# Down bias in the first expert loop, a merge in another order of rounds, expert choice in two groups

## The chip, the cores and the metric

The kernel runs on one NeuronCore of a Trainium2 chip. The metric is the device time of one execution in microseconds, less is better. TensorE (PE) multiplies, VectorE (DVE), ScalarE (ACT) and GpSimd (POOL) do elementwise work, GpSimd also issues the indirect DMAs, and SyncE (SP) issues the plain ones. Each engine takes its own instructions in the order in which they are written and waits at semaphores for the others.

## What is computed

Two layers over x of 16 x 128 tokens of width 256, in float32. Each layer adds a gated attention-like block and a gated mixture of 32 experts:

```python
x = x + jnp.tanh(g_xattn[0]) * _L0_xattn_ref(_layernorm(x), ...)   # long convolution with the context
x = x + jnp.tanh(g_ffn[0]) * _L0_ffn_ref(_layernorm(x), ...)       # 32 experts, 4 of them for each token
x = x + jnp.tanh(g_xattn[1]) * _L1_xattn_ref(_layernorm(x), ctx_2048, mask_BxS2_bk0)
x = x + jnp.tanh(g_ffn[1]) * _L1_ffn_ref(_layernorm(x), ...)       # 32 experts, up to 8, a threshold of 0.8
```

The first mixture takes the four highest logits (with a bias), a softmax over them, and for each chosen expert `outs = ((up + 1) * glu) @ w_down + b_down[gid]`. That last term is the down bias; it enters the sum over the four experts with the token's weight. The second attention is a softmax over the masked context of the same batch, and the second mixture chooses by probabilities.

## The kernel before

The kernel is written engine by engine; each engine's block lists its instructions in order and there is no scheduler. It runs in seven stages. First the convolution, 16 tiles of 128 tokens. Then `prepare(0)`: layer norm, router logits, choice of experts, and the tables that sort tokens by expert. Then `experts(0)`, a loop of 40 steps (one step is two tiles of 128 sorted rows). Then the merge. Then `prepare(1)`, `experts(1)` and the end, which adds two accumulators and stores.

**The choice in `prepare(0)`.** TensorE turns the normalised tiles two by two (`all_transposes`), ScalarE and VectorE copy the turned rows by turns (VectorE the odd pairs, L1351), and TensorE multiplies them with the router (L962). When all logits are there, VectorE runs `parameters()`, adds the bias, takes the eight highest of every tile (`v.max`, L1375), replaces them (L1397) and makes the mask of chosen experts (L1400). TensorE meanwhile runs `keep_warm(7)`, seven matmuls of constants whose result nobody reads, and then multiplies the mask (L973).

**The first loop.** In step v GpSimd gathers the rows of step v-1 (`gather`, L582) and scatters the results of step v-6 into `y_table` in device memory (L595). TensorE finds rows (L1018), turns x (L1027), multiplies gate and up of step v-4 (bias through a one-hot `sel` in fp32r, L1050, then L1052), turns h (L1060) and multiplies down of step v-6 (L1074); VectorE weighs that (L1557). The down bias is not added here.

**The merge.** It works on eight pairs of batches, q = 0 to 7, in rounds w. `pairs(w, (f, lag), ...)` calls f for pair w - lag if there is one. The listing of these calls is what sets each engine's order:

```python
GpSimd:  pairs(w, (sum_rows(2), -1), (sum_rows(1), -1), (scales(1), 0), (scales(2), 2), (sum_rows(0), -1))
VectorE: pairs(w, (add_rows, 0), (add_readout, 2), (mask_scores, 1))
ScalarE: pairs(w, (turned_attn, 2), (first, 1), (turned_route, 3), (turned_x, 1), (second, 2), (exponent, 1))
TensorE: pairs(w, (turn_attn, 2), (turn_route, 3), (readout, 2), (turn_x, 1), (route, 3), (scores, 1), (bias, -1))
```

For one pair, SyncE loads the four rows of each token from `y_table`; GpSimd adds them in three additions (`sum_rows`, L629); TensorE multiplies the weights with the down bias (`bias`, L1122); VectorE adds both to x (`add_rows`, L1596 and L1599) and takes mean and variance (L1605, L1608); GpSimd makes the scales of the layer norm (`scales(1)`, L637 to L640); ScalarE normalises (`first`, L835); TensorE turns x (`turn_x`, L1131), ScalarE copies it (L842), TensorE multiplies it with the context (`scores`, L1141); VectorE masks the scores (`mask_scores`, L1635 to L1641); ScalarE takes the exponential (`exponent`, L848); TensorE turns it (`turn_attn`, L1149), ScalarE copies (`turned_attn`, L854), TensorE multiplies with the context again (`readout`, L1157); VectorE adds it and takes mean and variance (`add_readout`, L1615 to L1621, then L1605 and L1608); GpSimd makes `scales(2)`, ScalarE normalises (`second`, also L835), and TensorE turns and multiplies for the second router (`turn_route` L1166, `route` L1175). Ahead of the rounds TensorE turns the weights (L1114), ScalarE copies them (L824) and GpSimd copies the home rows (L646).

**The choice in `prepare(1)`.** When all logits are there: row maximum, exponential on ScalarE (L743), division, eight highest per tile, a chain of short operations that keeps experts up to the threshold (L1382 to L1392), replacement, mask (L1400).

## Time and profile before

| what | us |
|---|---|
| median of 3 runs | 775.36 (775.06 to 776.37) |
| the profiled execution's own time | 774.35 |
| its span | 772.6 |
| first expert loop, about | 188.7 to 410 |
| merge, from its first load to its last statistics | 410 to 499 |
| choice and tables of the second layer | 499 to 540 |
| second expert loop and end | 540 to 772.6 |
| TensorE busy in the span | 608.2 (79%) |
| GpSimd busy | 506.9 (66%) |
| VectorE busy | 506.0 (65%) |

### The profile page before, as it was taken

The page shows a single profiled execution, that of the slowest core. Times are in us where ns is not written, and L with a number is a line of the kernel's source. Part 1 is how long each engine was busy: PE and PEld are TensorE (multiplying, and loading weights), DVE is VectorE, ACT ScalarE, POOL GpSimd, SP SyncE. Part 2 cuts the span into 40 slices and gives each one's busy share as a digit, 9 for nine tenths or more (in the row PEclk, how much of TensorE's full clock was granted, in tenths as well). Part 3 has the DMA queues.
Part 4 walks back from the last instruction along what each step waited for, and adds up shares of the span by engine and source line. Part 5 has one row for each costly group of instructions (what it writes and reads, how often), then busy time and mean ns, then how long its engine had stood idle before and what let it go on. Part 6 is the DMA issues. An engine that isn't in the chain of part 4 may idle for free.

```text
span 772.6 us, 13938 instructions
## 1 busy us (share of the span) xinstructions
PE 608.2 (79%) x3096; PEld 465.4 (60%) x3097; DVE 506.0 (65%) x1523; ACT 241.1 (31%) x785; POOL 506.9 (66%) x497
## 2 busy tenths in 40 slices
PE   4989999676877788787774776677999999999920
PEld 1444554643766666666652555534799888888820
DVE  5999998596777877878851566266556555555212
ACT  4441120140533334334321454302343333333200
POOL 5889996043677777777764986102468888888750
PEclk9999999898999999999986599568999999999985
DMA  8990003553232322222327933741244444444448
GB/s 280 398 382 0 1 10 154 152 147 79 76 103 76 96 74 82 82 83 90 96 84 297 401 138 126 243 112 38 63 76 77 79 81 80 72 78 74 74 45 326
DMA packets 49522, 96.98 MB, mean 126 GB/s; under 512 B 16964, under 2 KB 38085, under 8 KB 47184
## 3 DMA queue, kind: packets, MB, share of 16 engines
q1 hardware_dynamic: 30256, 62.35, 23.2%
q0 software_dynamic: 19200, 34.21, 20.1%
q8 instruction: 14, 0.23, 0.1%
q14 instruction: 20, 0.16, 0.1%
q10 hardware_dynamic: 32, 0.02, 0.0%
HBM read 71.65 MB, written 32.01 MB: 134 GB/s over the span
## 4 chain that ended last, share of the span: by engine, by line
DVE 25%; PE 19%; issue 19%; POOL 14%; DMA 13%; DVEq 5%; ACT 3%; SPq 1%; POOLq 0%; ACTq 0%
DMA acc<-X,idx_y 5%; PE bank L1043 4%; DVE scratch L1557 3%; DVEq L302 2%; POOL X L582 2%; DMA X<-table,idx_x 2%; POOL fold L514 2%; PE bank L1069 2%; POOL acc L598 2%; DVE xn L1508 2%; DVE found L1511 2%; POOL X L507 2%; PE bank L1052 2%; DVE vT L1535 1%; DMA wts<-y_table 1%
## 5 line engine op out<-in xcount | busy, mean ns | idle before, releaser
L598 POOL DMA_INDIRECT acc<-X,idx_y x60 | 95.5, 1592 | 25.1 <-issue 13.1
L582 POOL DMA_INDIRECT scratch<-table,idx_x x80 | 83.7, 1046 | 32.4 <-issue 22.1
L595 POOL DMA_INDIRECT y_table<-scratch,idx_y x80 | 80.6, 1008 | 28.0 <-issue 16.5
L902 PE MATMUL bank<-scratch,toep 128*128 128x512 f32 x192 | 88.7, 608 | 5.2 <-POOL scratch L498 2.5
L1043 PE MATMUL bank<-wts,scratch 128*128 x480 | 85.0, 330 | 2.2 <-issue 1.6
L1052 PE MATMUL bank<-wts,scratch 128*128 x320 | 81.9, 384 | 0.0
L582 POOL DMA_INDIRECT X<-table,idx_x x60 | 62.8, 1046 | 28.7 <-issue 14.9
L1043 PEld LDWEIGHTS bank<-wts,scratch 128*128 128x128 f32 x480 | 77.3, 190 | 7.0 <-issue 6.9
L902 PEld LDWEIGHTS bank<-scratch,toep 128*128 128x128 f32 x192 | 34.9, 193 | 48.3 <-issue 34.0
L1052 PEld LDWEIGHTS bank<-wts,scratch 128*128 128x128 f32 x320 | 55.9, 193 | 5.6
L1069 PE MATMUL bank<-wts,scratch 96*128 x240 | 56.7, 379 | 0.2 <-issue 0.2
L1018 PE MATMUL bank<-big,toep 128*128 x160 | 27.9, 297 | 28.3 <-DVE scratch L1516 18.3
L788 ACT ACTIVATE vT<-fold 128x256 f32<-128x256 f32 x40 | 16.7, 416 | 106.2 <-DVE fold L1525 106.2
L1557 DVE TENSOR_SCALAR X<-bank,X 128x256 f32<-128x256 f32 x60 | 26.3, 480 | 34.1 <-PE bank L1069 34.1
L1018 PEld LDWEIGHTS bank<-big,toep 128*128 128x128 f32 x160 | 21.2, 189 | 43.1 <-issue 43.0
L1069 PEld LDWEIGHTS bank<-wts,scratch 96*128 96x128 f32 x240 | 43.2, 190 | 5.2 <-issue 0.4
L776 ACT ACTIVATE X<-X (+1 forms) x120 | 24.6, 205 | 68.8 <-DMA X<-table,idx_x 67.1
L1497 DVE TENSOR_SCALAR toep<-iota_f,base,starts 16x128 f32<-16x128 f32 x80 | 26.5, 391 | 27.3 <-issue 27.3
L1074 PE MATMUL bank<-wts,mixed 128*128 x160 | 42.3, 389 | 0.0
L1298 DVE TENSOR_TENSOR prod<-bank,cols 128x512 f32<-128x512 f32 x64 | 40.9, 679 | 0.3 <-PE bank L902 0.3
L1013 PEld LDWEIGHTS bank<-big,scratch 128*128 128x128 f32 x240 | 32.1, 196 | 11.0 <-issue 9.8
L1013 PE MATMUL bank<-big,scratch 128*128 x240 | 33.2, 282 | 6.4 <-DVE scratch L1492 5.2
(258 smaller groups left out, 1353.5 us busy)
## 6 DMA issues: line engine op xcount, KB each, us to landing
wts<-in_experts SPq DMA_DIRECT2D x4, 3072.0 KB, 20.5
wts<-in_experts SPq DMA_DIRECT2D x4, 2560.0 KB, 9.4
wts<-y_table SPq DMA_DIRECT2D x8, 1024.0 KB, 13.0
table<-big SPq DMA_DIRECT2D x8, 512.0 KB, 3.1
cols<-in_ctx_cols SPq DMA_DIRECT2D x4, 512.0 KB, 8.4
big<-in_ctx_rows SPq DMA_DIRECT2D x4, 512.0 KB, 9.3
wts<-rev SPq DMA_DIRECT2D x4, 512.0 KB, 10.2
acc<-no_row SPq DMA_DIRECT2D x1, 2048.0 KB
```

The costliest lines, as they stand in the source:

```text
L582: g.indirect_dma_start(out=xt[:, p, t, :], out_offset=None, in_=table[m], in_offset=bass.IndirectOffsetOnAxis(ap=idx_x[:, p, t:t + 1], axi ...
L595: g.indirect_dma_start(out=y_table, out_offset=to, in_=y[:, p, t, :], in_offset=None, bounds_check=end, oob_is_err=False).then_inc(s[f"sc{ ...
L598: g.indirect_dma_start(out=acc[t], out_offset=to, in_=y[:, p, t, :], in_offset=None, bounds_check=end, oob_is_err=False, compute_op=ALU.add)\
L902: mm = t_.matmul(bank[n][:, :], toep[:, p, (lh - k) * P:(lh - k + 1) * P], kv[:, p, k, half * 512:(half + 1) * 512], start=(k == 0), stop= ...
L1013: mm = t_.matmul(bank[1][:, t * WT:(t + 1) * WT], marks_2[:, p, t, u, :], big[:, ds(e[n] * WT, WT)], start=(u == 0), stop=(u == 1))
L1018: mm = t_.matmul(bank[1][:, t * WT:(t + 1) * WT], marks[:, p, t, :], big[:, ds(e[t] * WT, WT)], start=True, stop=True)
L1043: mm = t_.matmul(bank[2 + p][:, t * 2 * P:t * 2 * P + 2 * I], xT_2[:, p, t * KB + k, u, :], wts[:, ds(e[n] * width + k * 2 * I, 2 * I)], s ...
L1052: mm = t_.matmul(dst, xT[:, p, (t * KB + k) * P:(t * KB + k + 1) * P], wts[:, ds(e[t] * width + k * 2 * I, 2 * I)], start=False, stop=(k = ...
L1069: mm = t_.matmul(bank[6 + p][:, t * D:(t + 1) * D], hT_2[0:I, p, t, u, :], wts[0:I, ds(e[n] * width + 4 * I, D)], start=(u == 0), stop=(u ...
L1074: mm = t_.matmul(bank[6 + p][:, t * D:(t + 1) * D], hT[0:I, p, t, :], wts[0:I, ds(e[t] * width + 4 * I, D)], start=True, stop=True)
L1298: v.tensor_tensor(prod[:, lh, half * 512:(half + 1) * 512].rearrange("p (n j) -> p n j", j=G), bank[n][:, :].rearrange("p (n j) -> p n j", ...
L1557: last = v.tensor_scalar(y[:, p, t, :], bank[6 + p][:, t * D:(t + 1) * D], wt_rows[:, ds(2 * v_ + t, 1)], None, ALU.mult)
```

## The change

Four things are changed.

**Down bias.** Its load moves from the start of the kernel to SyncE's queue behind the table writes; ScalarE rounds it to fp32r and VectorE stores the remainder in a second half, as with the gate and up biases. `down_pair` holds the bias and, behind it, the zero rows. In each step of the first loop TensorE multiplies the one-hot `sel` with both (`down_bias`: 512 columns that also clear the second half, then 256 columns), ahead of `h_turn`, and `down` adds to it. ScalarE makes `sel` one step later, in a function of its own. The turns and copies of the weights and `bias` in the merge go.

**Merge.** The home rows are copied after round 1. GpSimd adds in one instruction two pairs of rows (1024 elements a partition), VectorE adds the two sums to x. The order of the rounds is another on all four engines. The first half of the context for the readout is loaded during the first loop, into `prod`. The logits of the last four tiles go to another bank.

**Constants.** TensorE multiplies constants six times when the first sum is there and twice at the head of rounds 2 to 7.

**Choice.** In `prepare(0)` it runs in halves of 8 tiles, and validity and parameters stand between the copies of turned rows. In `prepare(1)` it runs in a group of 12 tiles and one of 4, each with an exponential of its own on ScalarE.

On GpSimd:

```diff
-            for w in range(-1, NQ + 2):
-                pairs(w, (sum_rows(2), -1), (sum_rows(1), -1), (scales(1), 0), (scales(2), 2), (sum_rows(0), -1))
+            def sum_rows(q, p):
+                two = y_rows[:, 2 * q:2 * q + 2, :, :]
+                pool.wait_ge(s_sums[q], 16)
+                g.tensor_tensor(two[:, :, 0:2, :], two[:, :, 0:2, :], two[:, :, 2:4, :], ALU.add).then_inc(C["hm"], 1)
...
+            for w in range(-1, NQ + 2):
+                pairs(w, (scales(1), 0), (sum_rows, -1), (scales(2), 2))
+                if w == 1:
+                    g.tensor_copy(home_rows, home_f[:, :].unsqueeze(2).to_broadcast([P, NT, NE])).then_inc(C["home"], 1)
```

On ScalarE:

```diff
+                def select(v, p):
+                    e = experts_of(ACTIVATION, v)
+                    wait(act, s["db"], v - 1)
+                    for t in range(2):
+                        last = a.activation(sel[:, p, t, :], eye2[:, ds(e[t], 1)].to_broadcast([P, P]), ACT.Copy)
+                    last.then_inc(s["sel"], 1)
...
-                pairs(w, (turned_attn, 2), (first, 1), (turned_route, 3), (turned_x, 1), (second, 2), (exponent, 1))
+                if w == NQ + 2:
+                    second(NQ - 1, 1)
+                    act.wait_ge(N[1]["e0"], 1)
+                    a.activation(lg[:, 0:NT - 4, :], lg[:, 0:NT - 4, :], ACT.Exp).then_inc(N[1]["e1"], 1)
+                    turned_route(NQ - 1, 1)
+                    continue
+                pairs(w, (second, 3), (turned_attn, 2), (first, 1), (turned_x, 1), (turned_route, 3), (exponent, 1))
```

On TensorE:

```diff
+                def down_bias(v, p):
+                    if isinstance(v, int) and v == 0:
+                        pe.wait_ge(s_down, 2)
+                    wait(pe, s["y"], v - 1)
+                    t_.matmul(bank[6 + p][:, :], sel[:, p, 0, :], down_pair[:, :, :], start=True, stop=False)
+                    mm = t_.matmul(bank[6 + p][:, D:2 * D], sel[:, p, 1, :], down_b[:, :], start=False, stop=False)
+                    mm.then_inc(s["db"], 1)
...
-            for w in range(-1, NQ + 3):
-                pairs(w, (turn_attn, 2), (turn_route, 3), (readout, 2), (turn_x, 1), (route, 3), (scores, 1), (bias, -1))
+            pe.wait_ge(C["hm"], 1)
+            keep_warm(6, 1)
+            for w in range(NQ + 3):
+                if 2 <= w < NQ:
+                    keep_warm(2, 1)
+                pairs(w, (turn_attn, 2), (readout, 2), (turn_x, 1), (turn_route, 3), (scores, 1), (route, 3))
```

On VectorE:

```diff
+                if m == 0:
+                    first, second = slice(0, NT // 2), slice(NT // 2, NT)
+                    turned(1)
+                    validity()
+                    turned(3)
+                    parameters()
+                    turned(5)
+                    v.memset(routed[:, :, NE:], NONE[m])
+                    biased(0)
+                    turned(7)
+                    link(v.memset(top[:, first, K:8], NONE[m]))
+                    take(first)
+                    biased(1)
+                    link(v.memset(top[:, second, K:8], NONE[m]))
+                    take(second)
                 else:
...
+                    for of in (slice(0, NT - 4), slice(NT - 4, NT)):
+                        probabilities(of)
+                        highest(of)
+                        keep_to_threshold(of)
+                        take(of)
...
-                link(v.tensor_tensor(two, two, bank[1][:, :], ALU.add))
-                dve.wait_ge(C["hm"], 3 * q + 4)
+                dve.wait_ge(C["hm"], q + 1)
+                link(v.tensor_tensor(by_two, by_two, y_rows[:, 2 * q:2 * q + 2, 0, :], ALU.add))
+                v.tensor_tensor(by_two, by_two, y_rows[:, 2 * q:2 * q + 2, 1, :], ALU.add).then_inc(C["add"], 1)
...
-                pairs(w, (add_rows, 0), (add_readout, 2), (mask_scores, 1))
+                pairs(w, (add_rows, 0), (mask_scores, 1), (add_readout, 2))
```

On SyncE:

```diff
+                    for n in range(2):
+                        sp.dma_start(down_raw[n * NE:(n + 1) * NE, :], down_bias0).then_inc(s_par2, 16)
...
+                if m == 0:
+                    sp.wait_ge(s_down, 2)
+                    sp.dma_start(memory[0], ctx_batch[0:NB // 2, :, :].rearrange("b s d -> s b d")).then_inc(s_mem[0], 16)
```

`biased(n)` waits for the logits of half n, adds the bias and calls `highest`; `highest`, `take` and `keep_to_threshold` are the searches, the replacement and the threshold chain for the tiles of one group, and `turned(n)` is the copy of turned rows.

In the merge, ScalarE's row for one round before: the attention's copy (bank4), `first` (X to xn), the route's copy (bank7), the copy of turned x (bank2), `second` (X to big), and the exponent.

```order
L854 ACTIVATE scratch<-bank4 128x256
L835 ACTIVATE xn<-X,shift,rstd 128x256 x2
L860 ACTIVATE mixed<-bank7 128x512
L842 ACTIVATE scratch<-bank2 128x512
L835 ACTIVATE big<-X,shift,rstd 128x256 x2
L848 ACTIVATE scratch,psum_row<-scratch,smax 128x128 x2
```

And after, with the same names:

```order
L834 ACTIVATE big<-X,shift,rstd 128x256 x2
L853 ACTIVATE scratch<-bank4 128x256
L834 ACTIVATE xn<-X,shift,rstd 128x256 x2
L841 ACTIVATE scratch<-bank2 128x512
L859 ACTIVATE mixed<-bank7 128x512
L847 ACTIVATE scratch,psum_row<-scratch,smax 128x128 x2
```

`second` has moved from ahead of the exponent, for the pair of two rounds back, to the head of the round, for the pair of three rounds back.

VectorE in the merge before: the end of `add_readout` and its statistics, then `mask_scores`, then `add_rows` of the next round.

```order
L1621 SCALAR_TENSOR_TENSOR X<-bank5,rinv,X 128x256 x2
L1605 BN_STATS stats<-X 128x6 x2
L1608 BN_AGGR mv<-stats 128x2 x2
L1635 SCALAR_TENSOR_TENSOR scratch<-mask_u8,bank3 128x256
L1639 TENSOR_REDUCE smax<-scratch 128x2
L1641 TENSOR_SCALAR smax<-smax 128x2
L1596 TENSOR_TENSOR X<-X,bank1 128x512
L1599 TENSOR_TENSOR X<-X,wts 128x512
```

And after, from `mask_scores` on:

```order
L1669 SCALAR_TENSOR_TENSOR scratch<-mask_u8,bank3 128x256
L1673 TENSOR_REDUCE smax<-scratch 128x2
L1675 TENSOR_SCALAR smax<-smax 128x2
L1649 RECIPROCAL rinv<-psum_row 128x2
L1650 TENSOR_TENSOR rinv<-rinv,valid_t 128x2
L1655 SCALAR_TENSOR_TENSOR X<-bank6,rinv,X 128x256 x2
L1639 BN_STATS stats<-X 128x6 x2
L1642 BN_AGGR mv<-stats 128x2 x2
L1632 TENSOR_TENSOR X<-X,wts 128x512
L1633 TENSOR_TENSOR X<-X,wts 128x512
```

The mask now stands ahead of the readout's addition instead of behind it.

TensorE in the merge after, one round: two constants (ones), turn of the attention, readout, turn of x, turn for the router, scores, route.

```order
L894 MATMUL bank1<-ones 128x512 x2
L1151 MATMUL bank4<-ident,scratch 128x128 x2
L1159 MATMUL bank5<-prod,scratch 128x256 x2
L1133 MATMUL bank2<-ident,xn 128x128 x4
L1168 MATMUL bank7<-ident,big 128x128 x4
L1143 MATMUL bank3<-cols,scratch 128x128 x4
L1177 MATMUL bank0<-rt1,mixed 128x32 x4
```

Before, the round was L1149, L1166, L1157, L1131, L1175, L1141 and the bias L1122, so the two steps for the router have moved behind the turn of x and behind the scores, and the constants stand where the bias stood.

## Rows read from the trace of the kernel before

**Rows 1.** Busy time by engine in one stretch: us, engine busy us (instructions), clock, DMA share, GB/s.
```profile
410.00:499.00 89.00, 55.64 (x262) 44.11 (x260) 45.80 (x136) 35.38 (x87) 54.80 (x86) 0.73 0.69 256
```

**Rows 2.** In order of time, first choice: start us, us, engine, line, operation, [idle before, releaser].
```profile
153.61 2.28 DVE L1209 TENSOR_REDUCE valid<-mask_u 128x16 f32<-128x2048 uint8 x1
...
154.75 6.17 PE L889 MATMUL bank<-ones 128*128 128x512 f32 x14
...
157.72 1.59 DVE L1375 MAX8 top<-scratch 128x8 f32<-128x32 f32 x16
...
162.37 0.69 DVE L1400 TENSOR_TENSOR skipv<-scratch 128x512 f32<-128x512 f32 x1
...
165.70 0.68 DVE L1411 TENSOR_REDUCE n_e<-bank 128x32 f32<-128x512 f32 x1
```

**Rows 3.** Groups by line, 230 to 380 us, first loop: count, busy us, mean ns, idle before.
```profile
L582 POOL DMA_INDIRECT scratch<-table,idx_x x56 | 58.9, 1051 | 17.7 <-issue 16.2 <-DVE idx_x L1514 1.0 <-DVE scratch L1557 0.6
...
L595 POOL DMA_INDIRECT y_table<-scratch,idx_y x56 | 56.6, 1011 | 17.1 <-issue 11.3 <-DVE idx_x L1514 5.8
...
L1050 PE MATMUL bank<-in_bp,sel 128*128 128x256 f32 x56 | 23.3, 415 | 0.0
```

**Rows 4.** In order of time, first loop, down product and its use.
```profile
303.72 1.03 PE L1074 MATMUL bank<-wts,mixed 128*128 x4
...
305.86 0.87 DVE L1557 TENSOR_SCALAR scratch<-bank,scratch 128x256 f32<-128x256 f32 x2
```

**Rows 5.** In order of time, head of the merge, GpSimd.
```profile
414.89 0.61 POOL L646 COPY wts<-home_f 128x512 f32<-128x512 f32 x1 [6.21 <-DMA wts<-y_table]
...
421.91 2.61 POOL L629 TENSOR_TENSOR wts<-wts 128x512 f32<-128x512 f32 x2 [2.33 <-DMA wts<-y_table]
```

**Rows 6.** In order of time, one round of the merge, all engines.
```profile
450.57 0.44 PE L1149 MATMUL bank<-ident,scratch 128*128 128x128 f32 x2 [2.62 <-ACT scratch L848]
...
451.04 0.38 ACT L854 ACTIVATE scratch<-bank 128x256 f32<-128x256 f32 x1 [0.53 <-PE bank L1149]
...
451.48 1.13 PE L1157 MATMUL bank<-wts,scratch 128*128 128x256 f32 x4
...
452.46 0.66 PE L1131 MATMUL bank<-ident,xn 128*128 128x128 f32 x4
452.72 0.88 DVE L1621 SCALAR_TENSOR_TENSOR X<-bank,rinv,X 128x256 f32<-128x256 f32 x2 [0.77 <-PE bank L1157]
...
453.86 1.14 PE L1141 MATMUL bank<-cols,scratch 128*128 128x128 f32 x8
...
454.90 0.22 POOL L637 TENSOR_SCALAR var_e<-mv 128x2 f32<-128x2 f32 x1
...
455.95 0.17 DVE L1641 TENSOR_SCALAR smax<-smax 128x2 f32<-128x2 f32 x1
...
456.55 1.09 ACT L835 ACTIVATE big<-X,shift,rstd 128x256 f32<-128x256 f32 x2 [2.80 <-POOL shift L640]
...
458.46 0.44 PE L1149 MATMUL bank<-ident,scratch 128*128 128x128 f32 x2 [2.60 <-ACT scratch L848]
```

**Rows 7.** Busy time by engine in one slice of two us; columns as in rows 1.
```profile
460.00:462.00 2.00, 2.00 (x8) 1.62 (x7) 0.45 (x2) 0.78 (x2) 1.83 (x3) 0.50 0.03 8
```

**Rows 8.** In order of time, a later round, TensorE.
```profile
487.04 1.06 PE L1131 MATMUL bank<-ident,xn 128*128 128x128 f32 x4
...
489.46 2.06 PE L1141 MATMUL bank<-cols,scratch 128*128 128x128 f32 x8
```

**Rows 9.** In order of time, VectorE: last statistics of pairs 0 and 7, last logits, mask.
```profile
438.50 0.25 DVE L1608 BATCH_NORM_AGGREGATE mv<-stats 128x2 f32<-128x6 f32 x2
...
498.65 0.25 DVE L1608 BATCH_NORM_AGGREGATE mv<-stats 128x2 f32<-128x6 f32 x2
...
505.66 0.63 DVE L1367 TENSOR_REDUCE row<-bank 128x16 f32<-128x512 f32 x1
...
517.52 0.69 DVE L1400 TENSOR_TENSOR skipv<-scratch 128x512 f32<-128x512 f32 x1
```

More of the change, by code:

```diff
@@ L814, in step @@
                         keep_weights(v - 2, p)
+                    if m == 0 and due(v, over, 3):
+                        select(v - 3, 1 - p)
                 if m == 1:
@@ L1357, in prepare, with probabilities @@
[L1357 to L1360 removed]
+                values = routed[:, :, 0:NE]
+                def probabilities(of):
+                    count = of.stop - of.start
+                    logits = bank[0 if of.start == 0 else 1][:, of.start * NE:of.stop * NE].rearrange("p (t e) -> p t e", t=count)
+                    dve.wait_ge(s["l"], of.stop // 2)
+                    over = lambda a, k: a[:, of].unsqueeze(2).to_broadcast([P, count, k])
+                    link(v.tensor_reduce(row1[:, of], logits, AX.X, ALU.max))
+                    v.tensor_tensor(lg[:, of, :], logits, over(row1, NE), ALU.subtract).then_inc(s["e0"], 1)
+                    dve.wait_ge(s["e1"], 1 if of.start == 0 else 2)
+                    link(v.tensor_reduce(row1[:, of], lg[:, of, :], AX.X, ALU.add))
+                    link(v.reciprocal(row2[:, of], row1[:, of]))
+                    link(v.tensor_tensor(values[:, of, :], lg[:, of, :], over(row2, NE), ALU.mult))
@@ new lines, in take, with turned, biased @@
+                def take(of):
+                    for t in range(of.start, of.stop):
+                        last = v.match_replace(taken[:, t, :], top[:, t, :], routed[:, t, :], GONE[m])
+                    link(last)
+                def turned(n):
+                    dve.wait_ge(s["tr"], n + 1)
+                    v.tensor_copy(xT_all[:, :, 2 * n * P:2 * (n + 1) * P],
+                                  bank[4 + n % 4][:, :].rearrange("p (k n) -> p k n", k=KB)).then_inc(s["xv"], 1)
+                def biased(n):
+                    dve.wait_ge(s["l"], n + 1)
+                    for c in range(2 * n, 2 * n + 2):
@@ L1396, in prepare @@
-                for t in range(NT):
-                    last = v.match_replace(taken[:, t, :], top[:, t, :], routed[:, t, :], GONE[m])
-                link(last)
+                    highest(slice(n * NT // 2, (n + 1) * NT // 2))
+                if m == 0:
+                    first, second = slice(0, NT // 2), slice(NT // 2, NT)
[12 more added lines that the diff above has]
+                    take(second)
+                else:
+                    v.memset(routed[:, :, NE:], NONE[m])
+                    for of in (slice(0, NT - 4), slice(NT - 4, NT)):
[3 more added lines that the diff above has]
+                        take(of)
```

157 lines of the change are left out of this document (56 added, 101 removed).

## The prediction, made before the change ran

> **What bounds the kernel now.** I read the busy time by stage first, then the rows in order of time inside each stage that the change touches. The stage that decides is the merge, 410 to 499 us [rows 1]: no engine is busy for more than 63% of it (TensorE 55.6 of 89.0 us, GpSimd 54.8, VectorE 45.8), and TensorE's granted clock is 0.73. A stage in which nobody is full is bound by latency, by one chain that goes round all engines once per round. So there the reader is to look for what each instruction waits for, and not for busy shares. The profiled execution took 774.35 us (span 772.6 and 1.75 around it), 1.0 us below the median of 775.36; the sum is made against 774.35 and the 1.0 is added at the end.
>
> **Choice of experts, first layer.** Behind VectorE's last copy of turned rows, which ends where validity starts (153.61), stand without a gap validity (2.28), the parameters, the bias, 16 searches of the highest values (1.59, to 159.31), 16 replacements (to 162.37) and then the mask [rows 2]. After the change validity, parameters and the first half of bias and searches stand between the copies, where VectorE waited for TensorE. Behind the last copy remain the replacements in two halves (1.5 each), half of the searches (0.8) and of the bias (0.4) and some short links, 4.5 us, so that the mask starts at 158.2 in place of 162.37: -4.2 us. What is late next: TensorE is in its seven constant matmuls until 160.92 [rows 2] and only then multiplies the mask. VectorE wants that product 3.3 us after the mask's start (165.70 - 162.37), at 161.5, and with about 1.1 us for the product it has it at 162.0. That gives 0.5 back: **-3.7 us**. Bounds: -4.2 if the constant matmuls don't hinder, and -1.5 if the two small loads of the down bias, put ahead of 16 moves of x in SyncE's queue, push the reload of x into the table writes that release the loop.
>
> **Down bias in the first loop.** Per step TensorE gets one fp32r matmul of 512 columns and one of 256. The nearest row is L1050, fp32r of 256 columns, 0.42 us a record that overlaps its neighbours [rows 3]; that makes 0.35 to 1.2 us a step, and I take 0.5, since records overlap. It needs cover, and the cover is GpSimd: a step takes 150 / 28 = 5.36 us, of which GpSimd's four indirect DMAs take 2 x 1.051 + 2 x 1.011 and four pauses of 0.30, 5.3 us in all [rows 3]. TensorE's down product ends at 304.75 and VectorE uses it from 305.86 [rows 4]: 1.1 us of slack shrink to 0.6, and nobody waits. On TensorE the bias product now waits for the weighing of two steps back, with the turn of h and the down product behind it; VectorE has done that weighing by then. ScalarE makes the selection one step later and waits there for the bias product before; nothing stands behind it in the step. **0 us**, bounds 0 and +8 (0.2 us in each of 40 steps). The 16 turns of weights and four copies at the merge's head go with the bias; they lay beside the load of y, so that is worth nothing.
>
> **The merge's start.** The first y rows have landed at 414.89, when GpSimd copies the home rows (0.61). It then makes three additions and stands in its queue for the second pair's rows until 421.91; its two additions there (2.61) come before the scales of the first pair, which end at about 421.91 + 2.61 + 1.6 = 426.1 [rows 5]. After: one addition of double size (2.6, like those two), two additions and statistics on VectorE (about 2.4: the 1.94 of [rows 6] for one addition with statistics and a little more), scales 1.6: 421.5. But the six constant matmuls start with the first sum at 417.5. Seven took 6.17 us at the high level [rows 2], so six take 5.3 there and 10.6 at the low level, at which they start after a long pause; they end at 425 to 428 and take most of the gain back. The readout of the first pair is added by 437 to 441, now 438.75 [rows 9]: **0 us**, bounds -2 and +2.
>
> **The merge's round.** This carries the forecast. Today a round is 458.46 - 450.57 = 7.89 us and goes so [rows 6]: TensorE turns the attention, ScalarE copies it (451.04), TensorE reads out (451.48), VectorE adds it and takes statistics (452.72 to 454.66), GpSimd makes the scales (454.90 to 456.51), ScalarE normalises with them (456.55, 1.09) and only then, as it stands behind that, makes the next exponent, which releases the next turn. The branch of turned x (452.46), scores (453.86) and mask (to 456.12) runs beside it. The change moves two things. ScalarE normalises for the router three rounds back, at the head of its round, so the exponent no longer stands behind that; but the first normalisation of the next pair now does. And VectorE masks the scores before it adds the readout. With these two orders the chain closes in another way, as one circle through both branches: second normalisation, copy of the attention, first normalisation, turn of x, copy, scores, mask, readout's addition and statistics, scales, second normalisation. Each link is either data or the order of one queue. Its length at the high clock, all from [rows 6]: from ScalarE's copy to the end of the mask 451.04 to 456.12 = 5.08; two reciprocal steps about 0.34 (as L1641, 0.17 each); addition and statistics 1.94; scales 1.61; second normalisation 1.09; hand-overs 0.13: **10.2 us**. At the low clock the turn of x takes 1.06 in place of 0.66 and scores 2.06 in place of 1.14 [rows 8], the readout ahead of the turn takes twice its 1.13 with little to hide it, and the route's turn ahead of the scores outlasts the copy: +2.7, 12.9 us.
>
> Which clock? At the high level the new round leaves TensorE idle in one piece of about 3.5 us, between the turn of the attention and its copy, as that copy stands behind the late normalisation. The two constant matmuls of a round stand behind the route product, thus ahead of this pause and not in it. Today's pauses of 2.6 us [rows 6] left the level full once and were followed by 0.50 in the slice of 460 to 462 [rows 7]. With a longer pause I take six rounds in ten at the low level, 11.8 us on average. From the readout of pair 0 to that of pair 6 are six such rounds; from pair 6 to pair 7 only scales, normalisation, copy, readout and addition remain, 1.6 + 1.1 + 0.3 + 1.1 (2.1) + 1.9 and hand-overs, 6.2 to 7.1, say 6.6. Today all seven take 498.90 - 438.75 = 60.15 [rows 9]. 6 x 11.8 + 6.6 - 60.15 = **+17.3 us**, between +7.2 (10.2 and 6.2) and +24.4 (12.9 and 7.1).
>
> A rule of the Trainium skill speaks against this change here: TensorE: Matmul & The Clock Gate, section "HAM oscillation — how this bites in real kernels", tells of a kernel whose bursts of matmuls were parted by waits and which fell to the low level in each of them, so that every burst started cold. By it every round would be a low one, the upper of those two ends. The trace shows this for some pauses only, so it stands below as a rival.
>
> **Choice, second layer, in groups of 12 and 4 tiles.** From the last statistics (498.90) to the mask are 18.6 us today, 6.8 of them a wait for the last logits, to 505.66 [rows 9]. The group of 12 starts in that wait, but its exponential stands on ScalarE behind scales and the last second normalisation (+2.8), so its values are there at +4.8; searches, threshold chain and replacements, scaled from today's 11.9 us of all work behind the wait, bring it to +11.6. The group of 4 then needs its chain of some 20 dependent steps of 0.2 us and four searches and replacements, +5.4. The mask starts at +17.0: **-1.6 us**, bounds -3.5 (a tail as short as its elements) and +1.
>
> **Sum.** 774.35 - 3.7 + 0 + 0 + 17.3 - 1.6 = 786.3; with the 1.0 to the median **787 us**. The second expert loop and the end only shift.
>
> **Rivals.** *The constant matmuls hold the clock.* All rounds 10.2, the first pair 1.4 earlier: 774.35 - 5.3 + 7.2 - 1.4 + 1.0 = 776 us. For it: the level outlasted one pause of 2.6 us. Against: the matmuls stand at the wrong end of the pause. *The circle isn't closed*, because a link that I take for queue order does not bind. The round is then ScalarE's own, 1.09 + 5.08 + an exponent of 0.9 and hand-overs, 7.2 us: 6 x 7.2 + 6.6 - 60.15 = -10.4, and 774.35 - 5.3 - 10.4 - 1.4 + 1.0 = 758 us. For it: every engine has idle time. Against: the listing of both queues. *Every round low*: +24.4, 794 us. *The first loop becomes TensorE's*, a loss by this alone: it decides once the added matmuls exceed the 1.1 us of slack, and 8 us on top of the forecast give 795 us.
>
> **How the numbers follow.** Forecast (mixed clock, 780 to 791) 0.50; every round low 0.13; first loop bound 0.07; clock held (772 to 780) 0.18; circle open 0.12. A measurement of this kernel can tell about 0.2% (1.6 us) from no change. Faster: 0.12 and a fifth of the case with the clock held, 0.16; within 0.2%: 0.08; slower 0.76. The range leaves out the open circle and some of the top: 771 to 795.
>
> **What would show it.** After the change one mask step follows the next on VectorE in 10 to 13 us, not in 8; ScalarE's normalisation for the router is released by GpSimd's scales in each round; TensorE idles over 3 us ahead of each readout, with 0.50 granted behind some of these pauses; the first loop keeps 5.3 to 5.4 us a step; the first mask starts near 158. The forecast is wrong if a round comes out under 8 us, or if the merge, from the landing of the first y rows to the last statistics, takes less than 3 us more than now.

## The result, and the profile after

| | before | after |
|---|---|---|
| median, us | 775.87 (775.06 to 776.99, 4 runs) | 818.48 (814.24 to 820.41, 4 runs) |
| span of the profiled execution | 772.6 | 818.6 |
| first mask of chosen experts starts at | 162.4 | 160.4 |
| first loop, first gather to end of last scatter | 221.6 | 246.1 |
| merge, first sum (or home copy) to last statistics | 84.0 | 107.1 |
| last statistics to the second mask | 18.6 | 17.6 |

The ratio is 1.054 (95% interval 1.050 to 1.059): slower, as forecast, but by 43 us where 12 were forecast, and outside the range. Between the two spans lie 46.0 us, more than between the medians, as the profiled execution after is 1.9 above its median and the one before 1.5 below. Two stages lose 47.6: the first loop 24.5 and the merge 23.1; the two choices give back some.

The first loop. Groups by line of the kernel after, 230 to 380 us; columns as in [rows 3].

```profile
L583 POOL DMA_INDIRECT scratch<-table,idx_x x52 | 56.6, 1088 | 25.2 <-DVE idx_x L1545 13.0 <-issue 10.7 <-DVE scratch L1588 1.5
...
L596 POOL DMA_INDIRECT y_table<-scratch,idx_y x52 | 52.6, 1012 | 17.0 <-issue 14.3 <-DVE idx_x L1545 2.8
...
L1055 PE MATMUL bank<-in_bp,sel 128*128 128x256 f32 x51 | 21.1, 414 | 15.6 <-ACT sel L784 12.1 <-issue 3.5
...
L1088 PE MATMUL bank<-down_pair,sel 128*128 128x512 f32 x26 | 15.2, 583 | 0.0
```

In 150 us GpSimd gathers 52 tiles, that is 26 steps, where it gathered 56 [rows 3]: a step takes 5.77 us in place of 5.36. GpSimd's idle time ahead of gathers grows from 17.7 to 25.2 us, and now VectorE's row numbers release it; it isn't the bound any more. TensorE, which had 0.0 idle ahead of the bias product of gate and up, stands still for 15.6 us, and ScalarE's `sel` ends 12.1 of them. One step in order of time shows the chain (kernel after; start, us, engine, line, operation, [idle before, releaser]):

```profile
304.63 0.36 PE L1055 MATMUL bank<-in_bp,sel 128*128 128x256 f32 x1 [0.38 <-issue]
304.82 1.05 PE L1057 MATMUL bank<-wts,scratch 128*128 x4
...
305.83 1.03 PE L1057 MATMUL bank<-wts,scratch 128*128 x4
...
307.00 0.42 DVE L1556 TENSOR_SCALAR fold<-bank 128x256 f32<-128x256 f32 x1 [0.37 <-PE bank L1057]
...
307.52 0.42 ACT L791 ACTIVATE vT<-fold 128x256 f32<-128x256 f32 x1 [2.51 <-DVE fold L1556]
...
307.84 0.37 ACT L802 ACTIVATE mixed<-bank 128x256 f32<-128x256 f32 x1
...
308.48 0.35 ACT L776 ACTIVATE scratch<-scratch  x2 [0.27 <-issue]
...
309.25 0.51 ACT L784 ACTIVATE sel<-eye 128x128 fp32r x2 [0.43 <-issue]
...
310.15 0.36 PE L1055 MATMUL bank<-in_bp,sel 128*128 128x256 f32 x1 [0.98 <-ACT sel L784]
...
311.35 1.02 PE L1057 MATMUL bank<-wts,scratch 128*128 x4
...
313.03 0.16 DVE L1545 SCALAR_TENSOR_TENSOR idx_x<-found,bank 128x2 int32<-128x2 f32 x1 [0.18 <-DVE found L1542]
...
313.39 0.42 DVE L1556 TENSOR_SCALAR fold<-bank 128x256 f32<-128x256 f32 x1
...
316.26 0.36 PE L1055 MATMUL bank<-in_bp,sel 128*128 128x256 f32 x1 [0.31 <-issue]
```

The products of one pair end; VectorE folds them, ScalarE takes the sigmoid, copies h, keeps the weights and only then, last in its step, makes the selection that the products of the next pair need. From one L1055 to the next this is 5.52 us, more than the 5.36 of a step before. The step behind it takes 6.11, and so they go on by turns, about 5.5 and 6.15: in the longer one the products end at 312.37, but VectorE folds them only from 313.39, as it is still busy with the search for the rows of the gather (its row numbers, L1545, at 313.03). So VectorE's queue lengthens the circle in every second step; that alternation was not tested by itself. The loss has two parts. Ten us are there by the seventh step: the first product of gate and up comes 3.4 us later behind the first gather, and then six steps take 5.5 us each where they took 4.4. The other 33 steps lose 0.45 each.

The merge. One round of the kernel after, in order of time:

```profile
473.83 0.17 DVE L1675 TENSOR_SCALAR smax<-smax 128x2 f32<-128x2 f32 x1
...
474.30 0.88 DVE L1655 SCALAR_TENSOR_TENSOR X<-bank,rinv,X 128x256 f32<-128x256 f32 x2
...
476.00 0.25 DVE L1642 BATCH_NORM_AGGREGATE mv<-stats 128x2 f32<-128x6 f32 x2
476.16 0.66 DVE L1632 TENSOR_TENSOR X<-X,wts 128x512 f32<-128x512 f32 x1
476.34 0.56 POOL L633 TENSOR_SCALAR var_e<-mv 128x2 f32<-128x2 f32 x1 [6.07 <-DVE mv L1642]
476.86 0.69 DVE L1633 TENSOR_TENSOR X<-X,wts 128x512 f32<-128x512 f32 x1
476.98 1.13 POOL L634 TENSOR_TENSOR rstd<-var_e,minus_half 128x2 f32<-128x2 f32 x1
...
478.22 0.50 POOL L636 TENSOR_SCALAR shift<-mv,rstd 128x1 f32<-128x1 f32 x2
...
478.75 1.09 ACT L834 ACTIVATE big<-X,shift,rstd 128x256 f32<-128x256 f32 x2 [3.84 <-POOL shift L636]
...
479.10 0.71 POOL L634 TENSOR_TENSOR rstd<-var_e,minus_half 128x2 f32<-128x2 f32 x1
479.75 0.36 ACT L853 ACTIVATE scratch<-bank 128x256 f32<-128x256 f32 x1
...
480.01 1.08 ACT L834 ACTIVATE xn<-X,shift,rstd 128x256 f32<-128x256 f32 x2
480.16 2.07 PE L1159 MATMUL bank<-prod,scratch 128*128 128x256 f32 x4 [4.44 <-ACT scratch L853]
...
482.03 1.06 PE L1133 MATMUL bank<-ident,xn 128*128 128x128 f32 x4
...
483.12 0.60 ACT L841 ACTIVATE scratch<-bank 128x512 f32<-128x512 f32 x1 [2.03 <-PE bank L1133]
483.78 2.08 PE L1143 MATMUL bank<-cols,scratch 128*128 128x128 f32 x8
...
485.89 0.42 DVE L1669 SCALAR_TENSOR_TENSOR scratch<-mask_u,bank 128x256 f32<-128x256 uint8 x1 [7.27 <-PE bank L1143]
...
486.80 0.17 DVE L1675 TENSOR_SCALAR smax<-smax 128x2 f32<-128x2 f32 x1
```

This is the circle that the prediction described: VectorE waits 7.27 us for the scores, TensorE 4.44 us for the attention's copy, ScalarE 3.84 us for the scales, GpSimd 6.07 us for the statistics, each for its neighbour on the ring. From one mask's end to the next are 13.0 us; the mask steps start at 460.46, 472.92, 485.89, 497.9, 510.4, 523.4 and 534.7. The clock in slices of this round (columns as in [rows 1]):

```profile
472.00:474.00 2.00, 2.00 (x16) 1.81 (x16) 1.01 (x4) 0.13 (x1) 0.00 (x0) 0.95 0.00 0
474.00:476.00 2.00, 1.72 (x6) 0.66 (x4) 1.86 (x8) 0.88 (x4) 0.00 (x0) 1.00 0.00 0
476.00:478.00 2.00, 0.00 (x0) 0.00 (x0) 1.93 (x6) 0.00 (x0) 1.58 (x2) 1.00 0.00 0
478.00:480.00 2.00, 0.00 (x0) 0.00 (x0) 0.58 (x4) 1.25 (x3) 1.62 (x6) 0.75 0.84 225
480.00:482.00 2.00, 1.84 (x4) 1.39 (x5) 0.00 (x0) 1.09 (x3) 2.00 (x3) 0.50 0.98 420
482.00:484.00 2.00, 2.00 (x10) 1.73 (x9) 0.00 (x0) 0.62 (x2) 0.72 (x1) 0.50 1.07 461
484.00:486.00 2.00, 2.00 (x12) 2.00 (x12) 0.11 (x1) 0.58 (x1) 0.00 (x0) 0.54 0.48 205
```

The mean over the merge is 0.74, no lower than the 0.73 of [rows 1], and yet in this round every product on the circle (readout, turn, scores, 480 to 486) runs at the low level. In the other rounds too the readout takes 2.07 or 2.08 us and the turn of x 1.06, the low price of [rows 8]; the scores take 1.16, 1.56, 1.6 or 2.08, so there the level comes back in some rounds, which makes gaps of 12.0, 12.5 and 13.0. The high level comes back at the end of the burst, is spent on the route product, the constants (which run until 475.5) and the pause, and is gone when the pause ends.

### The profile page after: what moved, and what is told of

It is laid out like the page before. It is cut to its first block, busy times and chain, and to the rows that moved or that the text cites. A ratio compares the mean times of both kernels' runs of the same rounds, so it can differ in the third digit from the quotient of the medians.

```text
span 818.6 us, 14055 instructions
## 1 busy us (share of the span) xinstructions
PE 636.6 (78%) x3148; PEld 486.5 (59%) x3149; DVE 509.1 (62%) x1545; ACT 243.7 (30%) x783; POOL 499.3 (61%) x481
## 4 chain that ended last, share of the span: by engine, by line
PE 41%; issue 16%; DVE 14%; POOL 12%; DMA 9%; ACT 4%; ACTq 3%; DVEq 1%; SPq 0%; POOLq 0%
PE bank L1057 8%; PE bank L1048 7%; PE bank L1074 4%; DMA X<-table,idx_x 3%; PE bank L894 2%; PE bank L1032 2%; PE bank L1079 2%; PE bank L1055 2%; POOL fold L515 2%; PE bank L1159 2%; ACTq L301 2%; POOL acc L599 2%; POOL X L508 2%; DMA acc<-X,idx_y 2%; PE bank L1018 1%
## 5 line engine op out<-in xcount | busy, mean ns | idle before, releaser
L583 POOL DMA_INDIRECT scratch<-table,idx_x x80 | 86.4, 1080 | 47.7 <-DVE idx_x L1545 23.8
L599 POOL DMA_INDIRECT acc<-X,idx_y x60 | 95.5, 1592 | 26.2 <-issue 12.1
L1048 PE MATMUL bank<-wts,scratch 128*128 x480 | 86.8, 335 | 2.6 <-issue 2.1
L1057 PE MATMUL bank<-wts,scratch 128*128 x320 | 82.7, 386 | 0.0
L894 PE MATMUL bank<-ones 128*128 128x512 f32 x100 | 54.5, 686 | 14.8 <-POOL wts L626 14.6
L1074 PE MATMUL bank<-wts,scratch 96*128 x240 | 58.4, 388 | 0.4 <-issue 0.4
L1055 PE MATMUL bank<-in_bp,sel 128*128 128x256 f32 x80 | 33.5, 419 | 26.8 <-ACT sel L784 19.1
L1588 DVE TENSOR_SCALAR scratch<-bank,scratch 128x256 f32<-128x256 f32 x80 | 35.0, 479 | 15.5 <-PE bank L1079 15.1
L633 POOL TENSOR_SCALAR var_e<-mv 128x2 f32<-128x2 f32 x16 | 5.2, 327 | 60.1 <-DVE mv L1642 59.7
L894 PEld LDWEIGHTS bank<-ones 128*128 128x128 f32 x100 | 20.8, 223 | 35.5 <-issue 35.3
## 6 DMA issues: line engine op xcount, KB each, us to landing
wts<-y_table SPq DMA_DIRECT2D x8, 1024.0 KB, 11.9
```

The lines of the kernel that those rows point to most:

```text
L583: g.indirect_dma_start(out=xt[:, p, t, :], out_offset=None, in_=table[m], in_offset=bass.IndirectOffsetOnAxis(ap=idx_x[:, p, t:t + 1], axi ...
L599: g.indirect_dma_start(out=acc[t], out_offset=to, in_=y[:, p, t, :], in_offset=None, bounds_check=end, oob_is_err=False, compute_op=ALU.add)\
L894: t_.matmul(bank[of][:, :].rearrange("p (c n) -> p c n", c=4), ones[:, :], wide, start=True, stop=True)
L1048: mm = t_.matmul(bank[2 + p][:, t * 2 * P:t * 2 * P + 2 * I], xT_2[:, p, t * KB + k, u, :], wts[:, ds(e[n] * width + k * 2 * I, 2 * I)], s ...
L1055: t_.matmul(dst, sel[:, p, t, :], in_bp[:, :], start=True, stop=False)
L1057: mm = t_.matmul(dst, xT[:, p, (t * KB + k) * P:(t * KB + k + 1) * P], wts[:, ds(e[t] * width + k * 2 * I, 2 * I)], start=False, stop=(k = ...
```

## Experiments

Stage times below are read from each kernel's trace as in the table above. All times are in us.

### Which part lengthens the merge

**VectorE's order turned back** (with the rest of the change kept):

```diff
-pairs(w, (add_rows, 0), (mask_scores, 1), (add_readout, 2))
+pairs(w, (add_rows, 0), (add_readout, 2), (mask_scores, 1))
```

> Of the changed kernel only the order of VectorE in the merge is turned back: it adds the readout of the pair before the last ahead of masking the last pair's scores. Theory of the circle: the second half of the circle (scores, mask, readout's addition) was closed by this order alone. With it turned back the readout's addition no longer stands behind the mask, a round falls from 12.3 to 8 to 9 us, and the merge (landing of the first y rows to the last statistics) from 107 to 75 to 85 us: 785 to 797 us in all. Rival, the clock: the rounds are long since TensorE is at its low level, and it stays there with any order, since pauses remain: the rounds stay over 11 us and the time over 810 us. Rival, ScalarE's order closes it: the time stays within 3 us of 818.

Measured 786.88; the merge takes 74.4 in place of 107.1, rounds are 7.5 us each from the second mask on, and the granted clock is 1.00 from 460 to 480 (columns as in [rows 1]):

```profile
460.00:480.00 20.00, 16.89 (x99) 12.14 (x98) 14.46 (x45) 11.00 (x29) 16.64 (x26) 1.00 0.35 132
```

The order of two calls on one engine costs 32.7 us, and it undoes more than the whole loss of the merge: 74.4 is 9.6 less than before the change. The rival that ScalarE's order alone closes the circle falls, since that order is unchanged here. Whether VectorE's new order would close one beside ScalarE's old order was not run. The clock follows the order: TensorE now waits 1.18 us ahead of a readout in place of 4.4, with the same constants, and the rival that it stays low with any order falls too.

**Constants left out** of the changed kernel, at the head and in the rounds:

```diff
-            pe.wait_ge(C["hm"], 1)
-            keep_warm(6, 1)
             for w in range(NQ + 3):
-                if 2 <= w < NQ:
-                    keep_warm(2, 1)
```

> The changed kernel without the constants in the merge, head and rounds, all else as it is. Theory of the circle: with the long pauses the constants buy nothing, so the rounds stay at 12 to 13 us and the time within 4 us of 818 (up to 4 more if some rounds lose the little high clock that they have). Rival, the constants themselves are the loss (they stand in TensorE's queue ahead of the turns and products): without them the merge is 10 us shorter or more, under 808 us.

Measured 817.01, merge 106.5. In the circle the constants cost and bring next to nothing (818.48 and 107.1 with them).

**Constants in the pause**, between `turn_attn` and `readout`, four in place of two:

```diff
-                if 2 <= w < NQ:
-                    keep_warm(2, 1)
-                pairs(w, (turn_attn, 2), (readout, 2), ...
+                pairs(w, (turn_attn, 2))
+                if 2 <= w < NQ:
+                    keep_warm(4, 1)
+                pairs(w, (readout, 2), ...
```

> The changed kernel, but in each round four constant products stand in TensorE's long pause (behind the turn of the attention, ahead of the readout) in place of two at the head of the round. Theory that the low level makes the circle long: with the pause filled the level stays high through readout, turn and scores, and a round falls from 12.5 to 10.5 to 11.5 us: the merge 7 to 14 us shorter, 804 to 811 us. Rival, the circle's length doesn't hang on the level, or four constants don't hold it: within 4 us of the changed kernel.

Measured 812.96, merge 101.9: 5.2 less, below the forecast. The rounds do what was expected, 10.8 us each from the second mask on in place of 12.4 on average; but the first gap is 13.2 where it was 10.0. In such a round readout, turn of x and scores all run at the high level:

```profile
480.89 1.03 PE L1159 MATMUL bank<-prod,scratch 128*128 128x256 f32 x4
481.75 0.65 PE L1133 MATMUL bank<-ident,xn 128*128 128x128 f32 x4
...
483.09 1.16 PE L1143 MATMUL bank<-cols,scratch 128*128 128x128 f32 x8 [0.25 <-ACT scratch L841]
```

So the circle's length at the high level is measured: 10.8 us. The low level adds 1.6 a round.

**Is the first normalisation a link?** Two idle activations of 128x256 (1.1 us a pair) on ScalarE, once ahead of the first normalisation, once behind the copy of the rows turned for the router:

```diff
+            def idle_pair():
+                for of in (base, place):
+                    a.activation(of[:, 0:D], X[:, 0:D], ACT.Identity, ...)
...
                         wait(act, free, q - 1)
+                        idle_pair()
```

> The changed kernel with two idle activations of 128x256 on ScalarE ahead of the first normalisation of each pair in the merge (1.1 us a pair; they write to rows that nobody reads). Theory of the circle: the first normalisation is a link of it, so each of seven rounds gets 1.1 to 1.3 us longer: the merge +7 to +10 us, the time 825 to 829 us. Rival, the rounds are set by something else (VectorE, GpSimd or TensorE's clock): less than 3 us more.

> The changed kernel with the same two idle activations, 1.1 us a pair, but behind the copy of the turned rows for the router, ahead of the exponent. Theory of the circle: this place is no link of it (ScalarE stands idle for 3.8 us later in the round, ahead of the second normalisation), so the merge changes by less than 2 us. Rival, ScalarE's time of a round counts wherever it lies: +7 to +10 us, as with the idle work ahead of the first normalisation.

Measured 821.26 and 818.18. Behind the copy they cost nothing, as expected: six rounds take 74.6 in place of 74.2. (The merge is even 3.2 shorter, all of it in the first gap, 6.5 in place of 10.0; why is open.) Ahead of the normalisation they cost only 1.9 in the whole merge, not 7 to 10: the expectation missed. The first two gaps shift, by -2.4 and +2.1; behind them a round with the scores at the same price is 0.3 longer (13.3 for 13.0, 12.3 for 12.0), and the last gap 1.1. The rows, in order of time, show why:

```profile
478.50 2.07 PE L1168 MATMUL bank<-prod,scratch 128*128 128x256 f32 x4 [4.45 <-ACT scratch L862]
...
479.47 1.09 ACT L843 ACTIVATE xn<-X,shift,rstd 128x256 f32<-128x256 f32 x2
480.61 1.12 PE L1142 MATMUL bank<-ident,xn 128*128 128x128 f32 x4
```

At the low level the readout takes 2.07 us and stands ahead of the turn of x on TensorE; it ends when the normalisation behind the idle work ends (480.57 and 480.56), so it covers both. So the same idle work was put into the kernel with the constants in the pause:

> The kernel with the constants in TensorE's pause (level held high, rounds of 10.8 us), with the two idle activations of 1.1 us ahead of the first normalisation. At the low level they cost only 0.3 us a round, since TensorE's readout of 2.07 us stood ahead of the turn of x and covered them. If that is the reason, then at the high level, where the readout takes half of it, the normalisation is the link: rounds of 11.6 to 12.0 us, the merge 5 to 8 us longer than 101.9. Rival, the normalisation is no link at either level: rounds of 10.8 to 11.1 us.

Measured 817.04, merge 109.2, which is 7.3 more than 101.9, with rounds of 11.9 us (one of 13.0):

```profile
480.41 1.13 PE L1168 MATMUL bank<-prod,scratch 128*128 128x256 f32 x4 [1.32 <-ACT scratch L862]
...
481.37 1.09 ACT L843 ACTIVATE xn<-X,shift,rstd 128x256 f32<-128x256 f32 x2
482.51 0.66 PE L1142 MATMUL bank<-ident,xn 128*128 128x128 f32 x4 [0.98 <-ACT xn L843]
```

Here TensorE waits 0.98 us for `xn`. The circle has two parallel links, the first normalisation and the readout; at the high level the one binds, at the low level the other.

### What lengthens the first loop

**Down bias left out.** No bias products, selection in its old place. Without that term the second layer chooses other experts, and its loop gathers 64 times in place of 60, some 10 us more; so the whole time isn't comparable, and the first loop is read from the trace.

> The down bias is left out of the computation altogether: no bias products on TensorE, and ScalarE makes the selection where it stood before, behind the copies of weights two steps back. All else as in the changed kernel. Both theories of the first loop (selection late, TensorE's load) give 5.4 us a step and 792 to 796 us, 24.5 us less than the changed kernel, with the merge unchanged at 107 us. If the loop stays long, the cause is neither, but the shared loads at its start (context rows, down bias) or the choice in halves.

**Selection late, without the bias products:**

> The down bias is left out (no bias products on TensorE), but ScalarE still makes the selection one step later, at the end of its step and with a register load of its own. Theory A (the late selection makes the gate and up products wait): the first loop keeps at least 15 of its 24.5 us, 808 to 816 us in all, and TensorE waits for the selection in most steps. Theory B (TensorE's bias products fill it): the loop falls to 5.4 us a step, 793 to 797 us.

Measured 808.35 and 824.78 (both with the longer second loop). The first loop takes 223.7 and 241.1. So 22.4 of the 24.5 us are the two things together. The late selection alone makes 17.4 of them, with no bias product on TensorE; the other 5.0 come with the bias products on top of it. They stand ahead of the turn of h in TensorE's queue, and ScalarE's copy of h is in the circle.

```profile
L1055 PE MATMUL bank<-in_bp,sel 128*128 128x256 f32 x52 | 21.5, 413 | 17.2 <-ACT sel L784 17.2
```

**Selection early, with the bias products.** The selection is made where it was; one more instruction of ScalarE copies it two steps later into a buffer of its own:

```diff
+                    wait(act, s["db"], v)
+                    a.activation(sel_d[:, :, :], sel[:, p, :, :].bitcast(fp32), ACT.Copy).then_inc(s_tanh, 1)
...
-                    t_.matmul(bank[6 + p][:, :], sel[:, p, 0, :], down_pair[:, :, :], ...
+                    t_.matmul(bank[6 + p][:, :], sel_d[:, 0, :], down_pair[:, :, :], ...
```

> The bias products stay on TensorE, but the selection for the gate and up products is made early again, in its old place; one more instruction of ScalarE copies it, two steps later, into a buffer of its own for the bias products. Theory A (late selection): the loop falls by 15 us or more, 795 to 803 us in all. Theory B (TensorE's load): it stays at 5.6 us a step or more, 812 to 820 us.

Measured 797.69, first loop 224.3. TensorE does all bias products here, 0.58 us and 0.28 us a step, and stands still ahead of neither the gate and up bias nor the down bias:

```profile
L1059 PE MATMUL bank<-in_bp,sel 128*128 128x256 f32 x56 | 23.3, 416 | 0.0
...
L1093 PE MATMUL bank<-down_pair,sel_d 128*128 128x512 f32 x29 | 16.9, 584 | 0.0
```

**One register load in place of two** (selection still last). `select` had its own load of the experts' numbers; here ScalarE loads both pairs' at once.

> The changed kernel, but ScalarE loads the experts of both pairs (for the weights of two steps back and the selection of three steps back) in one register load ahead of both, in place of one load each; the selection stays last in its step. If the second register load is what makes the selection late, the first loop falls by 12 us or more, from 246 to 234 us or less, and the time to 806 us or less. If the place in the step is it (selection last, one step late), the loop changes by less than 4 us.

Measured 820.71, loop 248.0. The second load is not the reason.

**Selection ahead of the sigmoid:**

```diff
+                    if m == 0 and due(v, over, 3):
+                        select(v - 3, 1 - p)
                     if due(v, over, 4):
                         sigmoid(v - 4, p)
...
-                    if m == 0 and due(v, over, 3):
-                        select(v - 3, 1 - p)
```

> The changed kernel, but in ScalarE's step of the first loop the selection stands ahead of the sigmoid in place of last. Theory of a circle in the loop: gate and up products, VectorE's fold, sigmoid, copy of the turned h, weights, selection, next gate and up products take one step after another, 5.5 us; with the selection ahead of the sigmoid it no longer hangs on the products of this step, but on the bias products two steps back, and the loop falls from 246 to 225 to 232 us, the time to 797 to 804 us. Rival, ScalarE loses by any selection that waits for the bias products and by its own register load: the loop stays over 238 us.

Measured 795.32, loop 224.8. The same instructions in another place: 21.3 us of the loop. So the cause is the place: the selection stood behind the sigmoid, which waits for the products of the step, while the next products wait for the selection.

### Both mended

> Both mendings together, and the computation whole: the selection for the gate and up products early with a copy for the bias products, and VectorE's merge order turned back (readout's addition ahead of the mask). If the two are independent their savings add: 22 us in the first loop and 33 us in the merge, 762 to 765 us in all, 1.3 to 1.6% under the kernel before. If the merge's gain hung on when its rows landed, or the level of TensorE's clock in it on the loop ahead, the merge comes out over 80 us and the time near 770 us or above.

> The selection ahead of the sigmoid, and VectorE's merge order turned back: the whole computation with no further instruction. If the circle in the loop is opened by the place alone, 763 to 770 us, beside 761.5 for the kernel that copies the selection. If not, 778 to 786 us, as with the merge mended alone.

Measured 761.47 (ratio to before 0.985, interval 0.979 to 0.990) and 764.71 (0.986, 0.984 to 0.989). Loops 222.0 and 221.9, merges 73.6 and 74.4. Both are faster than the kernel before, by 1.5% and 1.4%, with the whole computation; the second differs from the changed kernel by nothing but two calls moved. Over the merge of the first of them (columns as in [rows 1]):

```profile
414.00:489.00 75.00, 56.55 (x264) 38.16 (x264) 46.51 (x139) 34.03 (x86) 43.38 (x71) 0.88 0.67 256
```

TensorE is busy for 56.6 of 75 us where it was 55.6 of 89, with a clock of 0.88 for 0.73.

**What ScalarE's order and the constants are worth once the circle is open**, both on the first of these kernels:

> As the kernel with both mendings, and ScalarE's merge order turned back as well (turned route before turned x, the router's normalisation two rounds back and ahead of the exponent). Theory: ScalarE's new order is what shortens the round once VectorE's is right (the exponent no longer stands behind the second normalisation), so the round goes back from 7.5 to near 8 us or above and the time rises by 4 to 8 us. Rival, the single addition of twice the size and TensorE's order made the gain: no change within 2 us.

> As the kernel with both mendings, but TensorE multiplies no constants in the merge, neither at its head nor in the rounds (nor waits for the first sum at the head). Theory that the constants hold the high clock once the rounds are short: without them the rounds fall to the low level part of the time and last 8 to 9 us in place of 7.5, and the time rises by 4 to 12 us. Rival, that the short rounds hold the level by themselves: no change within 1.5 us, or 1 to 3 us less, since the constants stand ahead of real work.

Measured 774.66 and 768.77. ScalarE's old order makes the merge 85.2, 11.6 longer, and the whole 13.2 longer, more than expected. With VectorE's and ScalarE's old orders the merge is as long as before the change (84.0), so the single sum, the missing bias products, the constants and TensorE's new order together are worth nothing without ScalarE's new order. The constants, useless in the circle, are worth 7.3 here by the medians. The traces show 3.6 of that in the merge (77.2 for 73.6), but the profiled execution without constants, 765.73, is the shortest of its five: without them the gaps between masks run from 6.8 to 11.3 us and the clock is 0.77 from 440 to 460, where with them it is 1.00.

## Why the prediction was right and wrong

| term | forecast | measured |
|---|---|---|
| choice, first layer | -3.7 (-4.2 to -1.5) | -1.9 to the mask (160.4; other runs 158.1 to 160.3), -1.3 to the first gather |
| down bias in the first loop | 0 (0 to +8) | +24.5 |
| merge, to the first readout | 0 (-2 to +2) | +1.7 |
| merge, rounds | +17.3 (+7.2 to +24.4) | +21.4 |
| choice, second layer | -1.6 (-3.5 to +1) | -1.0 to the mask, -1.6 to the first gather |

**Choice, first layer.** The mask starts 1.9 earlier in the profiled run, and 2.1 to 4.3 earlier in the other kernels, whose code up to there is the same; the forecast of 158.2 is at the early end of that. The tail was sized well, 4.6 us from the end of VectorE's last copy of turned rows to the mask where 4.5 were forecast; in the profiled run that copy itself came 2.1 later than before. TensorE's seven constants are in the way as said: they run from 156.91 for 6.17 us, until 163.1.

**The first loop is the step that failed.** The prediction put it so: "ScalarE makes the selection one step later and waits there for the bias product before; nothing stands behind it in the step." It looked along ScalarE's queue, behind the instruction, and found nobody. It didn't look at the reader on the other engine: the gate and up products of the very next step want this selection. Nor at what stands ahead in the queue: the sigmoid, which waits for the products of this step. These two make a circle round ScalarE, TensorE and VectorE's fold, of 5.5 us in one step and 6.15 in the next. So a term put at 0, with a bound of +8, measured +24.5. The part that it did price, TensorE's two more matmuls, comes out near nothing when the selection is early: 0.58 and 0.28 us a step, as records that overlap, and +0.6 in the whole loop (224.3 to 223.7). With the selection late they add 5.0. The rival "the first loop becomes TensorE's" had a loss of the right sign but the wrong mechanism and a third of the size.

**The rounds: mechanism right, size too small.** The circle, its links and the place of the long pause are as described. The average of 11.8 us a round came out as 12.4 (from 463.54, the statistics of pair 0, to 537.80, those of pair 6), and the tail as 7.3 for 6.6, so that the term of +17.3 measured +21.4. Two sizes were off. At the high level the circle is 10.8 us and not 10.2: GpSimd's scales take 2.4 us (476.34 to 478.72) and not the 1.61 of [rows 6], and VectorE's two additions of the next pair now run beside them (more on this at the end). And the mix of levels was wrong: not six rounds in ten are low but all, as far as readout and turn go; only the scores are at the high level again in some. The rival "every round low", +24.4, is the nearer one. The rule of the Trainium skill that stood beside it (TensorE: Matmul & The Clock Gate, section "HAM oscillation — how this bites in real kernels") has bursts parted by waits each start at the low level. This trace agrees: the readout behind the pause took 2.07 or 2.08 us in every round, as at 480.16, where the granted clock was 0.50.

**The merge's start** came out at +1.7, within its bounds, and **the choice of the second layer** came out at -1.0 for -1.6.

Chances: 0.76 stood on slower, with 0.50 on a time that was 31 us too small. With the loop's term right, the sum would have been 812, or 819 with every round low.

## What to carry to other kernels

When an instruction is moved to a later place in its engine's queue, look not only at what stands behind it, but at who reads its result and what stands ahead of it that waits for that same reader; if the two meet, a loop has got a new shortest period, even if no engine has more to do. An order that gains on one engine can close such a ring with a new order on another: ScalarE's new order in the merge was worth 11.6 us beside VectorE's old order and was part of the ring beside the new one. Here two calls changed places on VectorE cost 33 us, on ScalarE the place of a selection cost 21 us, and neither order runs an instruction more than the other. Where work that is meant to hold the clock stands decides what it is worth: in this kernel two constants behind the burst brought next to nothing while a pause of 4.4 us followed, four in the pause took 1.6 us off a round, and with short rounds the constants were worth 7.3 us in all.

## What was not expected

GpSimd's small instructions last longer beside VectorE's additions. In the round above, L633 takes 0.56 us beside L1632 (0.22 in [rows 6]), ending 0.08 us behind it, and L634 takes 1.13 us beside L1633, against 0.71 at 479.10 with VectorE quiet. Near the end of the merge VectorE has no rows left to add, and the small instruction is short again, with a shorter wait on ScalarE behind it:

```profile
526.80 0.22 POOL L633 TENSOR_SCALAR var_e<-mv 128x2 f32<-128x2 f32 x1 [8.89 <-DVE mv L1642]
...
528.44 1.09 ACT L834 ACTIVATE big<-X,shift,rstd 128x256 f32<-128x256 f32 x2 [3.06 <-POOL shift L636]
```

The Trainium skill (SBUF — State Buffer, section "Who interferes with whom") says that a VectorE instruction with two inputs in SBUF contends with a GpSimd instruction that reads SBUF, and the second to come waits. L1632 and L1633 have two such inputs, and the trace agrees.

The mean granted clock says little about a latency chain: 0.74 in the slow merge and 0.73 before, while readout and turn on the chain went from mixed to all low. And the first gap between masks varied between kernels with the same rounds behind it (6.5 to 13.2 us); what sets it was not tried.
